# Down-projection weights: 512 KB loads in four slots in place of 128 KB loads in three

**Profiler page.** One profiled execution on the slowest core, in us unless ns is written; L12 is line 12 of the kernel. 1 busy time (PEld: TensorE's weight loads), 2 busy tenths in 40 slices (PEclk: granted clock), 3 DMA queues, 4 the chain that ended last, 5 costly groups with the idle time before them and its releaser, 6 DMA issues.

```text
span 5599.1 us, 63504 instructions; the slowest of 8 cores (5573.0 to 5599.1 us)
## 1 busy us (share of the span) xinstructions
PE 3618.8 (65%) x22715; PEld 1843.7 (33%) x22715; DVE 1818.1 (32%) x3536; ACT 1096.2 (20%) x2987; POOL 470.1 (8%) x693
## 2 busy tenths in 40 slices
PE   0556656565666527778888557999999016566665
PEld 0444445454444413222222343444443001111111
DVE  0222222222222340666767242000000899600000
ACT  0211111121111211344444211111114000000000
POOL 0000000000000000000000001111110003222222
PEclk9977778787877758777877778999999559898888
DMA  8211112111111252111110425999995005555555
GB/s 121 31 27 31 31 27 33 26 34 27 31 27 31 31 75 50 46 46 31 43 34 16 82 50 49 76 77 77 77 76 44 0 12 83 94 92 93 91 92 102
DMA packets 639896, 296.48 MB, mean 53 GB/s; under 512 B 526819, under 2 KB 616931, under 8 KB 637411
## 3 DMA queue, kind: packets, MB, share of 16 engines
q0 software_dynamic: 429024, 191.57, 31.0%
q10 hardware_dynamic: 102912, 58.74, 3.7%
q1 hardware_dynamic: 107652, 42.10, 3.4%
HBM read 433.54 MB, written 50.33 MB: 86 GB/s over the span
## 4 chain that ended last, share of the span: by engine, by line
PE 56%; DVE 21%; DMA 9%; issue 5%; ACT 4%; SPq 2%; another core or an unknown queue 2%; DVEq 1%; ACTq 0%; POOL 0%; POOLq 0%
PE pb L832 16%; PE pb L459 9%; DMA wdring<-wdT 8%; PE pb L496 8%; PE pb L671 4%; PE pb L654 4%; PE pb L965 4%; DVE xn_scr L441 3%; PE pb L650 3%; DVE C L916 3%; DVE xnT L445 3%; DVE C L918 3%; SPq L303 2%; PE pb L736 2%; PE pb L545 2%
## 5 line engine op out<-in xcount | busy, mean ns | idle before, releaser
L965 PE MATMUL pb<-U,wdring 128*128 128x512 bf16 x2048 | 583.9, 422 | 646.2 <-DMA wdring<-wdT 368.9
L832 PE MATMUL pb<-xnTf,wring 128*128 128x512 bf16 x4096 | 886.6, 380 | 0.8 <-ACT xnTf L802 0.8
L459 PE MATMUL pb<-xnT,wk_b 128*128 128x128 bf16 x8192 | 513.6, 230 | 436.3 <-DVE xnT L445 436.3
L459 PEld LDWEIGHTS pb<-xnT,wk_b 128*128 128x128 bf16 x8192 | 508.2, 104 | 445.6 <-issue 444.8
L683 DVE SCALAR_TENSOR_TENSOR pb<-mwin_s,slopes_l,pb 128x256 f32<-128x256 f16 x1019 | 483.4, 482 | 446.5 <-PE pb L671 427.7
L832 PEld LDWEIGHTS pb<-xnTf,wring 128*128 128x128 bf16 x4096 | 401.3, 98 | 486.2 <-issue 4.6
L965 PEld LDWEIGHTS pb<-U,wdring 128*128 128x128 bf16 x2048 | 186.1, 104 | 1043.5 <-issue 938.7
L693 ACT ACTIVATE ET<-pb 128x256 bf16<-128x256 f32 x1019 | 390.9, 384 | 481.2 <-DVE pb L683 387.8
L496 PE MATMUL pb<-wv_b,xnT 128*128 128x512 bf16 x2048 | 447.2, 379 | 0.0
L509 DVE TENSOR_TENSOR vstg<-pb,bvB 128x512 bf16<-128x512 f32 x128 | 88.5, 691 | 903.0 <-PE pb L496 903.0
L956 POOL DMA_DIRECT2D wdring<-wdT x512 | 271.2, 530 | 1034.0 <-PE pb L965 984.4
(11 more groups left out here) (85 smaller groups left out, 2719.7 us busy)
## 6 DMA issues: line engine op xcount, KB each, us to landing
wdring<-wdT POOLq DMA_DIRECT2D x512, 128.0 KB, 3.3
wring<-wupT POOLq DMA_DIRECT2D x64, 512.0 KB, 10.4
wring<-wgT POOLq DMA_DIRECT2D x64, 512.0 KB, 8.9
xTb<-xT POOLq DMA_DIRECT2D x32, 512.0 KB, 7.0
k_scr<-kstg ACTq DMA_DIRECT2D x32, 512.0 KB, 3.9
v_scr<-vstg ACTq DMA_DIRECT2D x128, 128.0 KB, 1.8
kh<-k_scr SPq DMA_DIRECT2D x16, 1024.0 KB, 5.4
vh<-v_scr SPq DMA_DIRECT2D x16, 1024.0 KB, 9.5
```

What stands on the lines that cost most here:

```text
L459: ins = eng.matmul(bank[:, 0:128], wk_b[:, (ft * H + hch) * 128:(ft * H + hch) * 128 + 128], xnT2[par][:, ft * 128:ft * 128 + 128], start= ...
L832: ins = eng.matmul(pb[bk0 + u][:, 0:UCH], wring[slot][:, ft * 128:ft * 128 + 128], xnTf[:, ft * TOKF + u * UCH:ft * TOKF + u * UCH + UCH], ...
L965: ins = eng.matmul(pb[bk0 + e4][:, 0:FHT], wdring[slot][:, e4 * 128:e4 * 128 + 128], Uap(it, tk0, FHT), start=(it == 0), stop=(it == IT - 1))
```

**Timings so far.**

- time, median of 2 runs: 5887.55 us (5828.56 to 5946.53)
- profiled execution, its own time: 5600.6 us
- span in the profile: 5599.1 us
- spans of the eight cores: 5573.0 to 5599.1 us
- PE busy in the span: 3618.8 us (65%)
- down projection, first to last matmul: 4594.6 to 5576.9 us
- share of the chain: `DMA wdring<-wdT`: 8%
- share of the chain: `PE pb L965`: 4%

**Reference program.**

```python
xn = _layernorm(x)
s  = attention(xn, Wq, Wk, Wv, Wo)       # causal, 16 heads, ALiBi
h  = fwht(xn * SU_ug) / SCALE
u  = silu(h @ W_gate.T * ...) * (h @ W_up.T * ...)
u  = fwht(u * SU_dp) / SCALE             # over INTER = 8192
g  = silu(u @ W_down.T * (Wscale_dp * SCALE))
x  = x + s * g                           # x: (2, 4096, 2048)
```

**Change tried.** K2 comes out as 4. One load now brings four tiles of 128 x 512 (512 KB in bf16) in place of one (128 KB), there are four slots in place of three, and a matmul instruction group that waits for one load holds 16 matmuls in place of four. Each row of a load still has 512 elements. The ring takes 16 KB of each partition in place of 3 KB, in a region that was reserved for earlier stages.

```diff
-    wdring = [at(f"wdring{i}", [128, 512], BF16, D + i * 1024)
-              for i in range(3)]
+    K2 = next(k for k in (4, 2, 1)
+              if IT % k == 0 and 4 * k * 1024 <= szD)
+    wdring = [at(f"wdring{i}", [128, K2 * 512], BF16, D + i * K2 * 1024)
+              for i in range(4)]
+    assert 4 * K2 * 1024 <= szD
...
-            for it in range(IT):
-                slot = gld % 3
-                prev_mm = ev_dn_mm.get(gld - 3)
-                ev_wd_ld[(ps, eog, it)] = OP("gpsimd",
-                    (lambda eng, eog=eog, it=it, slot=slot: eng.dma_start(
-                        wdring[slot][:],
-                        wdT_d[it * 128:it * 128 + 128,
-                              eog * 512:eog * 512 + 512])),
+            for it4 in range(IT // K2):
+                slot = gld % 4
+                prev_mm = ev_dn_mm.get(gld - 4)
+                ev_wd_ld[(ps, eog, it4)] = OP("gpsimd",
+                    (lambda eng, eog=eog, it4=it4, slot=slot: eng.dma_start(
+                        wdring[slot].rearrange("p (b c) -> p b c", b=K2),
+                        wdT_d[it4 * K2 * 128:(it4 + 1) * K2 * 128,
+                              eog * 512:eog * 512 + 512].rearrange(
+                                  "(b p) c -> p b c", p=128))),
                     waits=[ev_u_all, prev_mm], dma="wd%d" % slot)

-                def p4_dn(eng, eog=eog, it=it, slot=slot, tk0=tk0, g2=g2):
+                def p4_dn(eng, eog=eog, it4=it4, slot=slot, tk0=tk0, g2=g2):
                     bk0 = (g2 % 2) * 4
-                    for e4 in range(4):
-                        ins = eng.matmul(
-                            pb[bk0 + e4][:, 0:FHT],
-                            wdring[slot][:, e4 * 128:e4 * 128 + 128],
-                            Uap(it, tk0, FHT),
-                            start=(it == 0), stop=(it == IT - 1))
+                    for iti in range(K2):
+                        it = it4 * K2 + iti
+                        for e4 in range(4):
+                            ins = eng.matmul(
+                                pb[bk0 + e4][:, 0:FHT],
+                                wdring[slot][:, iti * 512 + e4 * 128:
+                                             iti * 512 + e4 * 128 + 128],
+                                Uap(it, tk0, FHT),
+                                start=(it == 0), stop=(it == IT - 1))
                     return ins
-                ws = [ev_wd_ld[(ps, eog, it)]]
-                if it == 0:
+                ws = [ev_wd_ld[(ps, eog, it4)]]
+                if it4 == 0:
                     ws += [ev_zg]
```

**Forecast.** It took the down projection to be bound by the round trip of three small slots. 982 us less 620 for loads and 20 for starts and seams gave 340 off 5888, about 5550, leaned to 5490 us, range 5230 to 5650.

**Effect.** The edit saved 6.0% of the run time.

The kernel became 6% faster: ratio of after to before 0.9401, 95% interval 0.931 to 0.9493. Both kernels have executions in which the cores of one die, or of both, show a lower granted clock and the time is some per cent longer, so the ratio, and the whole times of the experiments, go by executions without it.

A forecast was written before the change was run, and what follows sets the result against it.

The forecast's parts named there:

- The round trip of three slots as the limit: Down projection: issue, 3.3 us to landing, four matmuls, release and reissue in three small slots bound it, 1.76 us per issue.
- The gain of 340 us: Down projection: 982 us falls to 620, less 20 us for starts and seams, all on the path setting the end.
- 620 us of loads: Down projection after the change: 512 tiles of 128 KB at about 1.1 us make 560 us; at 90% filling, about 620.
- The stated 5490 us: Whole kernel: forecast time, leaned below about 5550 because the profiled execution of 5600.6 us would give 5260.
- The pace of 1.2 us per 128 KB: Down projection loads after the change: DMA-bound, with the engines filled to 90%, about 620 us in all.
- The other floor of the prediction: PE in the down projection: 2048 matmuls at 0.216 us each make 442 us.
- 20 us for starts and eviction seams: Down projection: allowance taken off the 360 us gain, leaving 340 us.
- The strongest way to no gain: Down projection: 512 KB loads at 6.9 us each, 880 us, saving only 100; kernel about 5790 us; chance within 2% 0.08.

**Why the prediction was right, and where two of its terms were off.**

**The main cause.** Before, TensorE waited 368.9 us for weight loads because the three slots of 128 KB came round too slowly: a slot's turn (load, matmuls, release, next issue) took 5.8 us (3 x 200/103 us, from 103 loads in 200 us) while the four matmuls of a load need 0.9 us. Four slots of four tiles (a tile is 128 KB of weights) put 16 tiles in flight in place of 3; the waits for loads fall to 46.0 us and the stage from 982 to 643 us. The smaller number of loads is not what gains: with sixteen slots of 128 KB, so all 512 small loads, the stage took 662 us and the kernel 5285.8 us. Larger loads by themselves need not gain: with 256 KB loads in two slots, four tiles with a turn of 7.9 us, it took 1018 us. A fourth 128 KB slot alone gave 852 us, 130 of the 339 us gained; the rest came with the larger loads in the four slots, as it does with sixteen small ones.

**The round trip of three slots as the limit: right.** The prediction read it from idle time that ended with a landing load, and from DMA engines only 0.56 busy. Sums made ahead of the runs gave the right order for three other sets of slots: from the same round trip 750 to 800 us for four of 128 KB (measured 852) and 920 to 1020 for two of 256 KB (1018), and from the pace of the kernel after 640 to 700 for sixteen of 128 KB (662). A slot's turn came out over a tenth longer than worked out: 6.2 us against 5.6 with four slots of 128 KB, 7.9 against 7.0 with two of 256 KB.

**The gain of 340 us: right in sum, by luck in its terms.** The prediction put the stage at 620 us of loads plus 20 us for starts and seams, 640 us; it took 643. On the slowest core the stage lost 339 us, and on core 1, from 967 to 622 us, 345. But both terms were off, as the next two paragraphs show, and their errors nearly cancel. Going by the 5600.6 us of the profiled execution before, the prediction named 5260 us, and the lowest time measured was 5264.39. The stated 5490 us was put between that and 5550, the sum from the median of 5888, and lies 176 us above the measured median of 5313.75, because I mixed two bases.

**The pace of 1.2 us per 128 KB, "DMA-bound": wrong, too slow.** I priced a load by the busy share of the DMA engines, about 1.1 us, and allowed 90% of filling. Measured: 1.02 us per 128 KB (33 loads of 512 KB in 135 us), at a DMA share of 1.10. The share did not stop at 0.9, nor at 1. In the stage after, TensorE is busy 466.6 us and waits 46.0 us for loads. The other floor of the prediction, 2048 matmuls at 0.216 us or 442 us, lies 25 us below that busy time, with the granted clock at 0.93 to 0.97 in the windows where it works. So TensorE, not the DMA engines, has most of what is left. The Trainium skill, "TensorE: Matmul & The Clock Gate", section "Step-by-step: what each phase is for", gives about 216 ns between back-to-back matmuls of 512 columns; the chain of waits of before, with 856 in 184.75 us, agrees.

**"20 us for starts and eviction seams": wrong, too small.** TensorE waited 131.1 us for ScalarE to evict the first group, that is, to move its four PSUM banks out through two buffers. They are freed by the combinations (times s, plus x), which stand on VectorE behind the second half of the Hadamard, and the prediction had no term for that half. It takes 245.5 us from the stage's first matmul on, before and after (4840.07 - 4594.6 and 4913.2 - 4667.7), and eight banks hold only two groups. When a group took 109 us, two groups nearly filled that time, and the wait was 28.2 us; at 59 us a group the time is lost. With the combinations put between the slices the wait vanished, the stage took 529 us and the kernel 5154.8. So the change by itself had some 450 us to give (982 - 529), and VectorE's order kept 114 of it back (643 - 529). Without that wait the stage is 91 us below the 620 that the prediction gave to the loads; with it, the sum came out.

**The strongest way to no gain, 512 KB loads at no more than the pace of the up and gate stage, 6.9 us each: did not come.** They went at 4.1 us. That earlier pace was TensorE's, as the prediction suspected: there 856 matmuls ran for 184.75 us in one stretch, without a wait, and each of its loads feeds 32 of them. Of the 27 issues from which the 6.9 us were worked out, three were already the down projection's; 32 matmuls at 0.216 us give the same 6.9.

**Busy time fell too, which was not forecast.** 583.9 us became 466.6 with the same 2048 matmuls. Two lines of the kernel before, one of the timeline and one of the chain of waits, show why:

```profile
5199.88 1.02 PE L965 MATMUL pb<-U,wdring 128*128 128x512 bf16 x4 [0.36 <-DMA wdring<-wdT]
...
5230.26 5.29 PE pb L965 x12
```

Four matmuls of one load count 1.02 us, and back to back at 0.216 us they would be 0.86. Three steps of 0.216 us and a last matmul of 0.376 us, the least of its row, make 1.02, so the end of each starved stretch counts 0.16 us more. By estimate, 0.16 us for each of the 375 waits for loads before is 60 us, and 3 us for the 21 after. In the second line 12 matmuls take 0.44 us each, twice as long; between 5230 and 5236 us the granted clock was 0.51, close to the lower level of 1.2 GHz. Over the windows from 5200 to 5400 us before and from 5045 to 5180 after it was 0.87 and 0.95. The lower clock would then have about the other half of the 117 us, some 60; no run separates the two.

**What to carry to other kernels.**

When an engine's idle time ends with a landing load while the DMA engines are half busy, work out a slot's turn (landing, use, release, issue) and divide by the tiles in all the slots: that is the pace. Here it fell with a fourth slot (1.94 to 1.55 us per 128 KB) and, at four slots, with loads four times as large (1.55 to 1.02, near the pace of the matmuls), but 256 KB loads in only two slots gave 1.98, because the turn grew as well. Before pricing such a gain, look what else each group of work must wait for at the faster pace: here a short wait, 28.2 us, grew to 131.1 because the work that frees the buffers stood behind 245 us of other work in the order of the same engine. The Trainium skill, "DMA: Bandwidth & Descriptors", section "Rules for kernel authors", asks for 1 MiB and more per DMA for the highest bandwidth. In this kernel 128 KB loads, with sixteen slots, came within 3% of the pace of 512 KB loads, where the pace is mostly TensorE's; no run here shows what larger ones would give where the DMA engines are the limit.

**What was not expected of the hardware.**

The DMA share is not a level that ends at 1: it reads 1.01 to 1.10 in the windows of the stage after that have loads, and 1.12 in one window with the combinations spread, at 179 GB/s, so a price worked out from share times time is no hard floor. A long landing time is no sign of a slow pace: the same 128 KB load landed in a median of 3.3 us with three slots, 3.8 with four and 11.8 with sixteen, and with sixteen the stage was the fastest of the three (982, 852 and 662 us). The times fit loads that wait for one another, but no run shows where they wait. VectorE's half of the Hadamard took the same 245.5 us while the DMA engines moved 81 GB/s before, and after 143 GB/s in its first half and 3 in its second.
